# Who splits the second turned half of x into high and low parts, and in which step, in a batch-pipelined cross-attention

**Profiler page.** The page is one execution under the profiler, slowest core; times in us unless marked ns, Lnnn a source line. Parts: engine busy times, 40 slices in busy tenths (PEclk is TensorE's granted clock), DMA queues, the critical chain, the costliest instruction groups (busy, mean ns, idle before and its releaser), DMA issues. The chain is left out here.

```text
span 2158.8 us, 38896 instructions
## 1 busy us (share of the span) xinstructions
PE 1829.2 (85%) x13630; PEld 1312.6 (61%) x13630; DVE 1237.4 (57%) x2533; ACT 963.4 (45%) x3104; POOL 159.2 (7%) x204
## 2 busy tenths in 40 slices
PE   5999999999999999999999999968666667657663
PEld 4788888888878888888888887722111112112132
DVE  5688788888888878888888878631000000000044
ACT  3666666666667666666666666630000000000000
POOL 1001010010010011001001101100000000000000
PEclk7999999999999999999999999979788788788765
DMA  5655656565556556656655665769999999999999
GB/s 158 156 147 157 155 138 162 143 158 140 155 150 164 138 147 157 157 133 165 156 135 149 169 149 134 235 246 411 422 422 422 422 422 422 423 422 422 422 362 386
DMA packets 126202, 519.96 MB, mean 241 GB/s; under 512 B 25693, under 2 KB 25693, under 8 KB 90942
## 3 DMA queue, kind: packets, MB, share of 16 engines
q1 hardware_dynamic: 105222, 460.68, 65.7%
q0 software_dynamic: 12112, 40.38, 5.3%
q10 hardware_dynamic: 8704, 16.78, 2.0%
HBM read 344.99 MB, written 38.40 MB: 178 GB/s over the span
## 5 line engine op out<-in xcount | busy, mean ns | idle before, releaser
L457 ACT ACTIVATE pr<-S,negmax 128x256 f32<-128x256 f32 x1024 | 476.7, 472 | 448.8 <-DVE negmax L641 440.3
L641 DVE TENSOR_REDUCE negmax<-S 128x2 f32<-128x512 f32 x512 | 350.7, 685 | 187.3 <-PE S L776 183.7
L1054 PE MATMUL OP<-ring,hT 128*32 128x512 f32 x1024 | 180.0, 867 | 159.4 <-DMA ring<-L_ffn_w_in 156.2
L786 PE MATMUL TP<-ident,pr 128*128 128x128 f32 x2048 | 308.1, 273 | 0.9 <-ACT pr L457 0.7
L786 PEld LDWEIGHTS TP<-ident,pr 128*128 128x128 f32 x2048 | 236.9, 140 | 2.1 <-issue 1.1
L979 ACT ACTIVATE o<-FP 32x512 f32<-32x512 f32 x32 | 18.8, 586 | 457.4 <-PE FP L1061 457.4
L1009 DVE COPY part<-OP 128x512 f32<-128x512 f32 x32 | 22.1, 691 | 348.3 <-PE OP L1057 348.3
L737 PE MATMUL A<-xT,w_q 128*128 128x256 f32 x1536 | 217.7, 292 | 1.5 <-DVE xT L594 1.5
L776 PE MATMUL S<-k_stack,q_stack 128*128 128x256 f32 x1024 | 210.7, 287 | 9.5 <-DMA k_stack<-qk 3.5
L737 PE MATMUL A<-cT,w_k 128*128 128x256 f32 x1536 | 215.6, 290 | 3.0 <-DVE cT L586 3.0
L746 PE MATMUL A<-w_o,oT 128*128 128x512 f32 x768 | 210.4, 409 | 0.7 <-DVE oT L632 0.6
(11 more groups left out here) (128 smaller groups left out, 2222.4 us busy)
## 6 DMA issues: line engine op xcount, KB each, us to landing
ring<-L_ffn_w_in SPq DMA_DIRECT2D x256, 1024.0 KB, 26.3
q_stack<-qk SPq DMA_DIRECT2D x512, 128.0 KB, 2.3
k_stack<-qk SPq DMA_DIRECT2D x512, 128.0 KB, 2.4
xt<-x_in SPq DMA_DIRECT2D x32, 512.0 KB, 3.8
ct<-ctx_in SPq DMA_DIRECT2D x32, 512.0 KB, 3.9
x<-x_in POOLq DMA_DIRECT2D x32, 512.0 KB, 4.9
x_scratch<-x POOLq DMA_DIRECT2D x32, 512.0 KB, 3.0
xr<-x_scratch SPq DMA_DIRECT2D x16, 1024.0 KB, 35.5
```

What stands on the lines that cost most here:

```text
L457: last = nc.scalar.activation(pr[:, s % 2, q, :], S[s % 2][:, T * q:T * q + T], ACT.Exp, bias=negmax[:, s % 2, q:q + 1], accum_out=den[:, ...
L641: nc.vector.reduce_max(negmax[:, s % 2, :], S[s % 2][:, :].rearrange("p (q t) -> p q t", q=TT), axis=AX.X, negate=True).then_inc(maxed, 1)
L786: last = turn(TP[hh % 2][:, T * kt + P * qt:T * kt + P * qt + P], pr[:, hh % 2, qt, P * kt:P * kt + P], ident[:])
L1054: last = mm(OP[n][B * c:B * c + B, :], hT[:, n, s, B * c:B * c + B], ring[:, PER * n + KC + c, D * s:D * s + D], start=(s == 0), stop=(s = ...
```

**Old kernel.**

| | us |
|---|---|
| median of 3 runs | 2160.96 (2154.91 to 2161.01) |
| profiled execution, its own time | 2160.68 |
| span of the profile | 2158.8 |
| TensorE (PE) busy | 1829.2 (85%) |
| VectorE (DVE) busy | 1237.4 (57%) |
| ScalarE (ACT) busy | 963.4 (45%) |
| GpSimd (POOL) busy | 159.2 (7%) |

**Computes.**

```python
x = x + jnp.tanh(g_xattn[0]) * xattn(layernorm(x), ctx, ctx, Wq, bq, Wk, bk, Wv, bv, Wo, bo)   # x: (32, 256, 512)
x = x + jnp.tanh(g_ffn[0]) * ffn(layernorm(x), gate_w, gate_b, w1, w2)
# in xattn, 16 heads of 32:
qh, kh, vh = split_heads(q @ Wq + bq), split_heads(k @ Wk + bk), split_heads(v @ Wv + bv)
attn = softmax(qh @ kh.T / sqrt(32))
out = (attn @ vh) @ Wo + bo
```

**Patch.** The first portion of x (step 10) is split as before. For the second portion, VectorE no longer makes both halves in step 12. ScalarE copies the high half out of M at the head of its step 13, in front of the exponentials of that step, and VectorE subtracts for the low half in step 13, behind the maximum, the copy of pT and the low half of k. The normalisation of x2, which stood behind both halves in step 12 of VectorE, now stands alone there, ahead of them. The instructions of TensorE are the same.

```diff
--- before.py
+++ after.py
@@ -497,6 +497,10 @@
                 attn, prep, fin, ahead = has(b, 0, B), has(b, -1, B - 1), has(b, 1, B + 1), has(b, -2, B - 2)
                 routing = has(b, GB + 1, B + 2) and k == 1
                 for s in range(H):
+                    if s == 13 and ahead:
+                        after(act, q_mm, 2 * (b + 2))
+                        after(act, xT_mm, 2 * (b + 3))
+                        copy(xT[:, 0, 2:4, :].rearrange("p a t -> p (a t)"), M[:, :]).then_inc(xT_hi, 1)
                     if attn:
                         exps(b, s)
                     if s % 2 == 0 and (attn if s >= 2 else fin):
@@ -586,6 +590,13 @@
                 nc.vector.tensor_tensor(cT[:, 1, 2 * i:2 * i + 2, :].rearrange("p a t -> p (a t)"), src, hi,
                                         ALU.subtract).then_inc(cT_lo, 1)
 
+            def low_half_x(n, i):
+
+                after(dve, xT_hi, 2 * n + i + 1)
+                nc.vector.tensor_tensor(xT[:, 1, 2 * i:2 * i + 2, :].rearrange("p a t -> p (a t)"), M[:, :],
+                                        xT[:, 0, 2 * i:2 * i + 2, :].rearrange("p a t -> p (a t)"),
+                                        ALU.subtract).then_inc(xT_lo, 1)
+
             def both_halves(n, i, dst, fill, hi, lo):
 
                 after(dve, fill, 2 * n + i + 1)
@@ -665,9 +676,11 @@
                         split_ctx(b + 1, (s - 2) // 4)
                     if s == 6 and k == 1 and fin:
                         add_residual(b - 1, q, 0)
-                    if s in (10, 12) and ahead:
+                    if s == 10 and ahead:
                         after(dve, q_mm, 2 * (b + 2))
-                        both_halves(b + 2, (s - 10) // 2, xT, xT_mm, xT_hi, xT_lo)
+                        both_halves(b + 2, 0, xT, xT_mm, xT_hi, xT_lo)
+                    if s == 13 and ahead:
+                        low_half_x(b + 2, 1)
 
                     if s == 0 and fin:
                         invert(b - 1, 1)
```

**Predicted.** TensorE was taken to bound the attention stage, busy 1084.59 of 1100 us. A 1.8 us later start less 0.4 given back, 1.4 us in each of 29 batches, makes 41 us: 2202 us, range 2185 to 2218.

**Outcome.** New time over old: 1.0322, so slower.

| | before | after |
|---|---|---|
| median, us | 2160.99 (2154.91 to 2161.82) | 2227.81 (2225.5 to 2239.95) |
| span of the profile, us | 2158.8 | 2223.8 |
| ratio | 1 | 1.0322 (95%: 1.0289 to 1.0355) |

The times are medians of four runs of each kernel. The kernel became 66.8 us slower, 3.1% by the medians. The sign was forecast and the size was not: 2227.81 lies above the range of 2185 to 2218.

What follows compares the result with a forecast made beforehand.

Steps and rivals of the forecast that it cites:

- The sign: Whole kernel: slower by over 0.3% at chance 0.92; within 0.3% and faster by over 0.3% at 0.04 each.
- The stall itself: End of step 13: TensorE starts on x2 at 730.05 instead of 728.27, 1.8 us later, with nothing else to do.
- VectorE itself is free by then: Step 13: VectorE's max, pT copy and k low half fit before 729.3, ahead of its subtraction.
- The term that was given back: TensorE's next wait, for ScalarE's x2T copy, about 0.41 us, should vanish as other engines catch up during the stall.
- The 0.44 us: Kernel before: a short wait of TensorE before starting on x2 at 728.27, which the change would remove.
- The clock: Attention stage, 200 to 1300 us: TensorE's granted clock read as 1.00; no clock loss entered the sum.
- The strongest way to the other side: ScalarE's copy runs early enough to hide; only the x2 wait goes, 0.44 us in some 25 batches, 11 us: 2150 us.

**Why the direction was right and the size was not.**

**The main cause.** TensorE works in program order and is the bound of the attention stage. At the end of step 13 it turns x2 into the PSUM bank that still holds x until its low half is made. The change puts that low half behind work of step 13 that takes until 1.7 us after TensorE is ready. TensorE's interval across this point, from the second portion of x to the first of x2, grew by 52.8 us over 29 batches, 1.82 us each; with GpSimd's addition left out of both kernels, which steadies the stalls, the change costs 52.7 us. The rest of the 66.8 us, some 14, is TensorE running at half clock behind eleven of the stalls: the next interval, to the second portion of x2, grew by 14.3 us.

**The stall itself was right.** The forecast let ScalarE's copy stand behind the second k high half and the oT high half, added the copy of 0.59 us and VectorE's subtraction of 0.69 us, and had TensorE start on x2 1.8 us later in each batch. Measured: 1.82. The copy lasted 0.62 us. The Trainium skill, "PSUM — Partial Sum Buffer", section "Engine vs sequencer instructions", says that the queues of ScalarE and VectorE are strict FIFO and that TensorE's matmuls start in program order though a weight load may overlap; by that rule, the trace agrees, with TensorE idle for 1.72 us in front of one transpose and the scores of step 14 started only behind it.

**"VectorE itself is free by then" was right by a hair only.** In one batch of the changed kernel VectorE ended the k low half at 762.57 (761.69 + 0.88), 0.1 us before ScalarE's copy of x ended at 762.67. Two queues held the low half back. VectorE's alone is enough: with ScalarE's copy given back to VectorE and only the subtraction left in step 13, the kernel took 2235.19 us. That ScalarE's alone would be enough too is read from these times and was not run: the subtraction needs a copy that ends at 762.67. With the move to ScalarE kept and both halves in step 12, it took 2154.28 us, against 2157.17 for the kernel before in the same comparison. So it is the step that costs, and not the engine.

**The term that was given back failed.** The prediction took 0.4 us a batch off, 29 times, 12 us in all, since it read an idle time of 0.41 us, put down to ScalarE's x2T copy, as a wait of TensorE that the stall would absorb. The row was one of a weight load (PEld), and the load still shows that idle time of 0.41 us after the change, with ScalarE's copy done 0.9 us earlier. The matmul beside it had no idle time, before or after: the sixteen small matmuls in front of it run until then. In the kernel before:

```profile
726.62 1.64 PE L746 MATMUL A<-w_v,cT 128*128 128x512 f32 x6
...
728.27 0.66 PE L729 MATMUL M<-ident,x 128*128 128x128 f32 x4
...
729.54 1.07 PE L798 MATMUL O<-pT,v 128*32 128x256 f32 x16
...
730.54 0.66 PE L729 MATMUL M<-ident,x 128*128 128x128 f32 x4
```

The interval from the first portion of x2 to the second was 2.26 us before and 2.24 after, in batches at full clock: 0.02 us given back, not 0.4.

**The 0.44 us was misread in the same way.** The forecast called it TensorE's "short wait" for x2. It too was the idle time of a weight load: the matmuls ended at 728.26 (726.62 + 1.64) and the transpose started at 728.27. This error did not reach the sum, which compares start times. TensorE did wait for x2 in the kernel before, but in 12 of the 29 batches, up to 1.78 us each and 11.9 us in all. That this comes near the forecast's 0.44 us in 25 batches, 11 us, is luck.

**The clock was left out of the sum.** The profile before showed 1.00 over the attention stage, and the forecast took it as given for a TensorE that would now stand idle in every batch. After the change the clock was 0.50 behind a stall of 2.63 us, and the interval from the first to the second portion of x2 was 3.1 to 3.8 us instead of 2.24 in 11 of the 29 batches. That makes it 14.3 us longer in all. The two missed terms, 12 and 14, are the 26 us between the forecast 41 and the measured 66.8.

What made a stall long is settled: each was 1.64 us plus what four small VectorE operations in step 11 lost beside GpSimd's addition of the bias to x2. With the addition the stalls were 1.63 to 3.33 us; with it left out, 1.64 or 1.65 in every batch, and the clock did not fall once over the 29 batches. What decides whether the clock falls behind a given stall is not settled: nine of the eleven falls followed stalls of 2.45 us and more, but two followed stalls of 1.84 and 2.09, and behind stalls of 2.54 and 3.06 it did not fall. The Trainium skill, "TensorE: Matmul & The Clock Gate", section "What's actually happening", says that the engine's clock is throttled by default, at 1.2 GHz, and that activity releases it. By that rule, the trace agrees in kind, with 1.00 ahead of the idle time and 0.50 behind it.

**The strongest way to the other side** was that ScalarE's copy would hide and only the wait for x2 would go, 2150 us. It did not come about in this kernel, as the copy stood behind the k and oT halves. With copy and subtraction both in step 12 the time came near it, 2154.28 us: TensorE's waits for x2 fell from 11.9 to 3.7 us, but 4.4 us of real waits for ScalarE's x2T copy took the place of part of them. Bringing the normalisation forward, alone, gave nothing: with only that changed the kernel took 2162.52 us against 2157.17.

**What to carry to other kernels.**

When an operation that frees a shared PSUM bank moves to a later step, compare its new end, through every queue that it now stands in, with the moment at which the bound engine wants the bank; which engine does it matters less. An idle time shown for weight loads is a wait of TensorE only if the matmul beside it shows one too. And a stall put into an engine that had been busy throughout can cost more than its length: look at what the clock does behind it.

**What was not expected of the hardware.**

A VectorE operation on 128x2 elements took 0.97 to 1.25 us instead of 0.16 when it fell into GpSimd's addition of SBUF tensors. In the batch with the stall of 2.63 us it ended at 714.30 and GpSimd's addition at 714.28. Eleven such rows stand in the changed kernel, one in each of the eleven batches with a stall of 2.45 us and more, and none in either kernel without the addition. In the changed kernel it was always one of the first two of the four small operations, which read two SBUF tensors each. With the normalisation brought forward alone, and with the high half back on VectorE, the third was held up as well, 1.21 us in three places, and it reads one tensor; the fourth, which reads two, never was. The Trainium skill, "SBUF — State Buffer", section "SBUF: two separate sides", says that VectorE and GpSimd share one pair of ports under an exclusive lock, taken on VectorE's side by operations with two SBUF inputs among others; by that rule, the trace agrees, 1.15 us for such an operation beside GpSimd's 2.53 for its two. Why the third, with one SBUF tensor, was held up too stays open. Leaving the addition out took 20 us of 2158 off the whole kernel before, though GpSimd is busy for 7% of the span.
